# Base rows fetched ahead of the former tile's write, and a first message chunk in three parts

### What does this kernel compute?

```python
# layer 1, per expert e and layer l
aggr = segment_sum(h[src], dst, n) * inv_deg
h = relu(aggr @ Wl[e, l] + bl[e, l] + h @ Wr[e, l])
# each node: sum over its two best experts of gate * h
x = layernorm(x + L0)
# layer 2, (i1, i2, i3) from path_indices
contrib = coeff * x[src][:, i1, :] * edge_attr[:, i2, :]    # 64 paths, 32 wide
edge_out[:, i3, :] += contrib
x = layernorm(x + zeros.at[dst].add(edge_out))
```

### What does the change do?

In the sorted tiles, BASE of tile j is fetched before the write of tile j-1, except at j = TR (12), the first tile that reads `once`, where the order stays. Its semaphore is split by parity, and two waits for earlier writes are added. In the messages, the first chunk is multiplied in tiles 4 to 7, 2 to 3 and 0 to 1, each after its own gathers; half of the next chunk's register offsets are read between the first and second of these parts, the other half after the third.

```diff
-            if j > 0:
+            if j == TR:
+
+                pool.wait_ge(row_stored[0], 16 * (TR // 2))
                 write(j - 1)
                 base(j)
+            elif j > 0:
+                base(j)
+                write(j - 1)
...
+        pool.wait_ge(row_stored[0], 16 * TR)
         write(SLOTS - 1)
...
-                dve.wait_ge(base_loaded, 16 * (j + 1))
+                dve.wait_ge(base_loaded[half], 8 * (j - half) + 16)
...
-        sp.wait_ge(x1_loaded[0], 16 * (G // 2))
+        sp.wait_ge(x1_loaded[0], 16 * (G // 4))
         load(1, 1)
...
-        for j in [*range(G // 2, G), *range(G // 2)]:
+        for j in [*range(G // 2, G), *range(G // 4, G // 2), *range(G // 4)]:
             nc.gpsimd.indirect_dma_start(out=X1[0][0:EP, j, :], out_offset=None, in_=dram["x_mid"],
-                                         in_offset=bass.IndirectOffsetOnAxis(ap=keep["src"][0:EP, j:j + 1], axis=0)).then_inc(head_loaded if j >= G // 2 else x1_loaded[0], 16)
+                                         in_offset=bass.IndirectOffsetOnAxis(ap=keep["src"][0:EP, j:j + 1], axis=0)).then_inc(head_loaded if j >= G // 2 else middle_loaded if j >= G // 4 else x1_loaded[0], 16)
...
         multiply(0, 0, off, slice(G // 2, G)).then_inc(head_ready, 1)
-        dve.wait_ge(x1_loaded[0], 16 * (G // 2))
-        multiply(0, 0, off, slice(0, G // 2)).then_inc(products_ready, 1)
+
+        next_rows = [dve.alloc_register(f"next_off{j}") for j in range(PC)]
+
+        def load_next_rows():
+            dve.load(next_rows, keep["path"][0:1, 2 * PC:3 * PC])
+
+        def load_next_paths():
+            regs = [dve.alloc_register(f"path_off{next(made)}") for _ in range(PC)]
+            dve.load(regs, keep["path"][0:1, 3 * PC:4 * PC])
+            return [dve.snap(r, True, min_val=0, max_val=D - EXT) for r in next_rows + regs]
+
+        load_next_rows()
+        dve.wait_ge(middle_loaded, 16 * (G // 4))
+        multiply(0, 0, off, slice(G // 4, G // 2))
+        dve.wait_ge(x1_loaded[0], 16 * (G // 4))
+        multiply(0, 0, off, slice(0, G // 4)).then_inc(products_ready, 1)
...
                     with dve.If(turn > 0):
                         off = load_paths(0)
                         chunk()
+                        load_next_rows()
                         dve.sem_inc(waited_v, 1)
+                    paths[0] = load_next_paths()
+                    continue
```

### What did one profiled run look like?

The page is one execution under the profiler, slowest core; times in us unless marked ns, Lnnn a source line. Parts: engine busy times, 40 slices in busy tenths (PEclk is TensorE's granted clock), DMA queues, the critical chain, the costliest instruction groups (busy, mean ns, idle before and its releaser), DMA issues.

```text
span 1500.9 us, 26747 instructions
## 1 busy us (share of the span) xinstructions
PE 1402.6 (93%) x5927; PEld 754.2 (50%) x5938; DVE 954.9 (64%) x2521; ACT 540.3 (36%) x1106; POOL 396.2 (26%) x331
## 2 busy tenths in 40 slices
PE   7999999999999899998999389999999999999990
PEld 4998775544444455565555134444444444444430
DVE  7999735422100466666777577777776767677777
ACT  3012002201000456565564422234243534544473
POOL 0000013000000134432222574553453334433300
PEclk9999999999999999999999699999999999999995
DMA  4000103353021434333443355454355445543501
GB/s 147 0 0 0 57 10 124 142 193 123 35 91 43 155 131 136 127 115 120 144 150 106 100 160 148 137 161 142 120 160 143 128 117 149 149 130 115 166 15 69
DMA packets 96795, 167.24 MB, mean 111 GB/s; under 512 B 36398, under 2 KB 36649, under 8 KB 96685
## 3 DMA queue, kind: packets, MB, share of 16 engines
q1 hardware_dynamic: 50877, 90.07, 17.7%
q0 software_dynamic: 45696, 75.84, 17.6%
q10 hardware_dynamic: 112, 0.20, 0.0%
HBM read 139.83 MB, written 26.07 MB: 111 GB/s over the span
## 4 chain that ended last, share of the span: by engine, by line
PE 83%; DMA 5%; ACT 3%; issue 3%; DVE 3%; POOL 2%; DVEq 1%; ACTq 0%; SPq 0%; POOLq 0%
PE ps L1527 36%; PE ps L952 18%; PE ps L1009 8%; PE ps L871 7%; PE ps L994 5%; PE ps L898 3%; DMA AROW<-counts,LIST 2%; DMA shared_kept<-in_edge_attr 2%; ACT SUM L1441 2%; PE ps L970 1%; PE ps L922 1%; DVE ROW L1274 1%; PE ps L872 1%; POOL shared_kept L314 1%; PE ps L1043 1%
## 5 line engine op out<-in xcount | busy, mean ns | idle before, releaser
L1527 PE MATMUL ps<-PR,S 125*128 125x512 f32 x1352 | 597.9, 601 | 29.8 <-ACTq L1369 23.0
L1527 PEld LDWEIGHTS ps<-PR,S 125*128 125x128 f32 x1352 | 248.5, 191 | 339.9 <-issue 339.9
L1203 DVE TENSOR_TENSOR PR<-X,X 125x256 f32 (+1 forms) x656 | 219.3, 410 | 81.9 <-PE ps L1528 75.2
L1203 DVE TENSOR_TENSOR PR<-X,shared_kept 125x256 f32 x640 | 218.8, 416 | 78.8 <-PE ps L1528 71.4
L1174 POOL DMA_INDIRECT X<-x_mid,IDX x152 | 246.6, 1622 | 57.9 <-issue 40.5
L743 DVE TENSOR_TENSOR RL<-H,RH 128x512 fp32r<-128x512 f32 x240 | 156.3, 684 | 91.2 <-ACT RH L421 80.0
L1009 PE MATMUL ps<-W,shared_kept 128*128 x384 | 183.5, 600 | 1.3 <-ACT shared_kept L440 1.1
L724 DVE TENSOR_TENSOR AG<-ps,BB 128x512 f32<-128x512 f32 x40 | 27.6, 691 | 198.6 <-PE ps L952 198.4
L952 PE MATMUL ps<-W,shared_kept 128*128 128x512 f32 x320 | 140.8, 593 | 0.0
L952 PE MATMUL ps<-W,XT 128*128 128x512 f32 x320 | 140.6, 592 | 0.0
L410 ACT ACTIVATE H<-AG 128x512 f32<-128x512 f32 x40 | 25.3, 633 | 262.7 <-DVE AG L724 262.7
(11 more groups left out here) (229 smaller groups left out, 1247.9 us busy)
## 6 DMA issues: line engine op xcount, KB each, us to landing
shared_kept<-in_edge_attr SPq DMA_DIRECT2D x10, 2000.0 KB
X<-in_edge_attr SPq DMA_DIRECT2D x9, 2000.0 KB
hidden<-H SPq DMA_DIRECT2D x40, 256.0 KB, 2.0
W<-in_Wl SPq DMA_DIRECT2D x8, 1024.0 KB, 7.0
W<-in_Wr SPq DMA_DIRECT2D x8, 1024.0 KB, 8.9
BB<-in_bl SPq DMA_DIRECT2D x28, 256.0 KB, 4.4
counts<-H SPq DMA_DIRECT2D x10, 640.0 KB, 2.9
ROW<-x_mid SPq DMA_DIRECT2D x1, 2560.0 KB, 9.8
```

The source lines that it names most:

```text
L1203: ins = nc.vector.tensor_tensor(PR[c % 2][0:EP, tiles, j * EXT:(j + 1) * EXT], X1[half][0:EP, tiles, bass.ds(off[j], EXT)], X2[half][0:EP, ...
L1527: nc.tensor.matmul(bank, onehot, PR[c % 2][0:EP, j, :], start=False, stop=True, skip_group_check=True)
```

### How long did it take before?

| | before |
|---|---|
| median of three runs | 1505.34 us |
| profiled execution, its own time | 1502.6 us |
| its span | 1500.9 us |
| TensorE busy | 1402.6 us (93%) |
| VectorE busy | 954.9 us (64%) |
| ScalarE busy | 540.3 us (36%) |
| GpSimd busy | 396.2 us (26%) |
| mean granted TensorE clock | 0.977 of full speed |

### Faster or slower?

Change in run time: +1.3%.

| | before | after |
|---|---|---|
| median | 1505.59 us (four runs, 1503.49 to 1506.33) | 1523.6 us (four runs, 1521.88 to 1529.91) |
| ratio after / before | | 1.013, 95% interval 1.0099 to 1.016 |
| span of the profiled execution | 1500.9 us | 1522.4 us |
| TensorE's first matmul of the second message group | 892.04 us | 886.42 us |
| TensorE's last message matmul | 1461.22 us | 1482.36 us |

The kernel became 18 us slower. Up to the second message group it was ahead by 5.6 us; the groups after that took 26.8 us more.

The account below looks back on a forecast made before the run. TensorE was taken to set the pace, idling for AROW in the sorted tiles and nearly gapless beyond. 1.69 us of the long wait and 2.45 of five small ones made 4.1; with 1.2 at the last tile, 5.3: 1500.0 us, range 1497.5 to 1503.0.

Parts of the forecast that it names:

- Beyond, TensorE is nearly gapless and carries the shift to the end.: Message groups behind the sorted tiles: the 5.3 us won earlier was to reach the kernel's end, TensorE having almost no gaps.
- The sorted tiles, forecast to win 5.3 us: Second half of the sorted tiles: 4.1 us less TensorE idling for AROW, plus 1.2 us at the last tile's base.
- TensorE's longest wait for AROW: First of six waits in the sorted tiles' second half, 3.75 us: AROW comes 1.69 us earlier, about 2.1 us stay.
- The last tile's base: End of the last sorted tile: VectorE waited 1.38 us for its base, which will long be there, 1.2 us won.
- AROW's landing stretches because three fetches now queue together.: Sorted tiles, strongest way to no gain: only the last tile's 1.2 us kept, 1504 us; within 0.2% had chance 0.21.
- The split first chunk, forecast to win nothing: Messages: VectorE free about 1 us sooner, counted as nothing because the next group's edge rows load only after the last gather.

### Why was the prediction wrong?

**The main cause.** The changed kernel was forecast to take 1500.0 us, with a chance of 0.04 for slower, and took 1523.6. What made it slower is the place of VectorE's message loop in its program. The change put 29 instructions net ahead of a loop of 290: 33 for the first chunk in three parts, less four in the sorted tiles. From then on VectorE stood still at the jumps back, in the first turns twice: 1.85 us behind the jump and 2.94 us behind the first multiply at the second turn, while the instruction queue carried 121 packets instead of 81. With nothing but 29 semaphore increments that nobody waits for, put ahead of its loop, the kernel before took 1534.77 us instead of 1503.25; with sixteen such increments the changed kernel took 1494.12. No other part of the change is needed for the loss, and none prevents the cure.

**How the fetches fit.** Six kernels, with the loop in five places, show where it may stand. At instructions 1051 to 1340, 1055 to 1344 and 1100 to 1389 it runs free, with 81 packets; at 1071 to 1360 and 1084 to 1373 it pays, with 121. From the second message group's first matmul to the last the free ones took 568.7 to 569.4 us, those that pay 594.7 to 598.9. In those that pay, the second stop is behind instruction 1092 or 1093. A border there, and one more somewhere behind 1344 and not behind 1360, explains all: the loops that pay cross both borders, those that run free only one. The Trainium skill, Runtime: NRT & Kernel Launch, section Instruction fetch mechanics, says that most engines hold their code in two blocks of 256 instructions, and that a taken branch to a target outside them forces a fetch before execution can continue. The traces agree: with that block the second border is estimated at 1093 and 256, that is 1349, which lies between 1344 and 1360, and the fetches show as 40 packets more. The runs measure one border and bound the next; that a loop within two blocks stays held and one over three does not is what all six do, though no run tried another loop length.

**"Beyond, TensorE is nearly gapless and carries the shift to the end."** This is the step that failed: that what is won in the sorted tiles reaches the end unchanged, since TensorE hardly idles in the messages. It held for the trace of the kernel before (569.4 us with 1.9 us of idling) and was taken over for the changed program without asking what its new instructions move. VectorE has little to spare: in the kernel before it waited 1.3 to 1.7 us per chunk for TensorE. At the first jump back of the changed kernel it stood 7.3 us instead of 1.74, of which 4.8 us are the two stops and most of the rest is the read of the register offsets behind the first of them. The 5.6 us more came through as 5.64 us of idle TensorE; the next two jumps gave 5.26 and 5.85 us. At the later ones no wait of TensorE was over 1.23 us: the stops were shorter there, and chunks that go to two destination windows, with 18 matmuls instead of 16, leave VectorE more time (2.5 us of waiting per chunk). Behind these three the granted clock was 0.50 to 0.51, the 1.2 GHz level, for 5.9, 2.7 and 4.3 us; TensorE was busy 6.5 us longer in all, and idle 20.1 us longer. From the second message group's first matmul to the last the changed kernel took 26.8 us more, against 5.6 won in front of it. The two profiled executions lie 21.5 us apart (1500.9 and 1522.4 us), the medians 18.

**The sorted tiles, forecast to win 5.3 us.** The fetch of the rows that a tile is added to (base) no longer stands between the former tile's write and the fetch of the next neighbour counts (AROW), for which TensorE idled. The mechanism was right and the size too small: alone, this part won 9.2 us (1503.25 to 1494.07). In the traces, from the first aggregation matmul of the sorted tiles to the last tile's transposes, it took 318.63 us instead of 326.59. (The changed kernel took 319.00; its profiled execution reached these tiles 1.74 us later than that of the kernel before and idled 1.28 us longer ahead of the second group, which is why only 5.6 us were to be seen there.) The term that was mis-sized is TensorE's longest wait for AROW, 3.75 us, of which 2.1 were to stay: all of it went. AROW was issued 1.7 us sooner behind the write, as forecast, but it also landed sooner: in 6.5, 6.9 and 5.9 us in the three kernels that fetch base ahead of it, in 4.6, 4.7 and 4.6 us in the three that do not. And the clock that the long wait had cost came back on top: before, the 4.8 us after it ran at a mean granted clock of 0.65; without the wait the same work ran at 1.00. That is worth an estimated 1.7 us (0.35 of 4.83), for which the forecast had no term; with the 6.2 us of waits it makes 7.9 of the 8.0 us. The last tile's base, 1.2 us forecast, came about as forecast, behind this stretch: VectorE's wait fell from 1.38 to 0.27 us.

**"AROW's landing stretches because three fetches now queue together."** The feared way to no gain did not happen. Over the sorted tiles AROW's median time from issue to landing was 5.1 us before and 4.8 after. The way in which the time did end on the other side, instruction fetches, was not among those weighed.

**The split first chunk, forecast to win nothing.** Right: with both parts and sixteen idle increments ahead of the loop the kernel took 1494.12 us, with the sorted tiles' part alone 1494.07. From the first gather to TensorE's first matmul of the second group passed 50.53 us with the split and 50.69 without. The forecast's reason was that the second group's edge rows, loaded only behind the last gathers, hold that group back, so that work done sooner only lengthens TensorE's idling. VectorE did wait for that load in both kernels (2.17 and 3.61 us). The lengthening is not shown: TensorE idled 2.74 us before that group in the changed kernel, but 0.41 in the same kernel with the sixteen increments, against 1.46 before. What the part brought was only the instructions that move the loop, and with them the whole loss.

### What carries over to other kernels?

Code put in front of a long loop moves the loop, and where the loop stands can cost more than the code wins: here sixteen instructions that do nothing were worth 29 us in one kernel and cost 28 in the other. After such a change, compare the packets of the instruction queue, and look at the first instructions behind a jump back for idle time whose releaser is "issue"; try the loop a few instructions further on before judging the change. And test the parts of a change alone: one of these two won 9.2 us, and the whole lost 18.

### What did the runs show of the hardware?

- VectorE can stand 1.8 to 3.4 us behind a jump back and up to 2.9 us more a few instructions on. A loop of 290 instructions runs free or pays this according to where it starts in the program, down to a difference of 16 instructions.
- The same fetch cost much in the first turns (1.85 and 2.94 us) and little later: at the turn near 1104 us of the changed kernel VectorE stood 2.78 us in all, of which the read of the offsets was 2.19. The packets were fetched there too, and sooner: two between 1098 and 1100 us, while the multiplies ahead of the jump ended at 1101.4; at the second turn two came between 904 and 906 us, and the multiplies ended at 906.2. Why they came sooner stays open; no run took the other DMA traffic away.
- TensorE, idle for 5.64 us, came back at a granted clock of 0.51 (the 1.2 GHz level) for about 6 us, so that the stop of 5.64 us cost 8.5 (9.96 us for sixteen matmuls instead of 7.11).
